# Two 64-column tiles for the in-chunk product, and an earlier second product of exponentials, in a chunked scan with a mixture of experts

**Profile.** The page is one execution under the profiler, slowest core; times in us unless marked ns, Lnnn a source line. Parts: engine busy times, 40 slices in busy tenths (PEclk is TensorE's granted clock), DMA queues, the critical chain, the costliest instruction groups (busy, mean ns, idle before and its releaser), DMA issues. The chain is left out here.

```text
span 2982.7 us, 56939 instructions
## 1 busy us (share of the span) xinstructions
PE 2599.7 (87%) x17932; PEld 2179.2 (73%) x17933; DVE 2235.0 (75%) x4151; ACT 1767.1 (59%) x3188; POOL 1750.8 (59%) x1484
## 2 busy tenths in 40 slices
PE   4408655999999999999999769999999999999997
PEld 3407544888788878887888658888888788888886
DVE  7797424878787878787878758787878787878786
ACT  2301214666666666666666556666666676766664
POOL 3291773666566656665666536665666566666664
PEclk9756787999999999999999979999999999999999
DMA  5500686000000000000000130000000000000001
GB/s 186 195 7 36 158 178 165 18 14 17 15 17 14 17 15 17 14 17 15 17 14 17 46 121 18 15 17 15 17 15 17 15 17 14 18 15 17 14 18 58
DMA packets 98274, 121.75 MB, mean 41 GB/s; under 512 B 13222, under 2 KB 75344, under 8 KB 97104
## 3 DMA queue, kind: packets, MB, share of 16 engines
q1 hardware_dynamic: 81900, 95.51, 10.0%
q0 software_dynamic: 10256, 13.11, 2.6%
q10 hardware_dynamic: 5780, 9.02, 1.0%
HBM read 83.38 MB, written 42.61 MB: 42 GB/s over the span
## 5 line engine op out<-in xcount | busy, mean ns | idle before, releaser
L1206 POOL TENSOR_TENSOR xdec<-xdt,gr 128x512 f32<-128x512 f32 x258 | 269.4, 1044 | 941.1 <-DVE xdt L1396 941.1
L1389 DVE SCALAR_TENSOR_TENSOR conv<-psX,gr,conv 128x256 f32<-128x256 f32 x1560 | 665.2, 475 | 74.4 <-ACT conv L1283 73.6
L1299 ACT ACTIVATE psSeg<-psSeg 128x512 f32<-128x512 f32 x520 | 302.7, 582 | 590.2 <-PE psSeg L1532 586.9
L1558 PEld LDWEIGHTS psYd<-xdt,dec 128*128 128x128 f32 x4096 | 501.5, 194 | 114.7 <-issue 114.7
L1558 PE MATMUL psYd<-xdt,dec 128*128 128x64 f32 x4096 | 490.1, 273 | 0.0
L1403 DVE TENSOR_TENSOR dec<-psSeg,CBT_e 128x512 f32<-128x512 f32 x520 | 354.9, 682 | 89.3 <-ACT psSeg L1299 89.3
L1444 DVE TENSOR_TENSOR acc<-acc,psSO 128x256 f32<-128x256 f32 x258 | 108.2, 419 | 361.6 <-PE psSO L1592 361.6
L1223 POOL TENSOR_TENSOR y<-y,zs 128x512 f32<-128x512 f32 x256 | 330.6, 1291 | 20.1
L1220 POOL TENSOR_TENSOR y<-y,xt 128x512 f32<-128x512 f32 x256 | 330.1, 1289 | 0.0
L1283 ACT ACTIVATE conv<-psX,gr 128x256 f32<-128x256 f32 x520 | 277.7, 562 | 25.9 <-PE psX L1509 16.8
L1509 PE MATMUL psX<-xn_hi,wx_hi 128*128 128x260 f32 x1048 | 225.4, 297 | 65.2 <-issue 64.4
(11 more groups left out here) (245 smaller groups left out, 5792.6 us busy)
## 6 DMA issues: line engine op xcount, KB each, us to landing
wgu<-in_L_ffn_w_gate_up SPq DMA_DIRECT2D x32, 256.0 KB, 3.1
wst<-in_L_attn_W_in ACTq DMA_DIRECT2D x16, 512.0 KB, 3.6
wst<-in_L_attn_W_out SPq DMA_DIRECT2D x16, 512.0 KB, 3.9
wst<-in_L_attn_W_in SPq DMA_DIRECT2D x16, 512.0 KB, 3.6
gr<-grp_dram SPq DMA_DIRECT2D x18, 272.0 KB, 2.8
grp_dram<-grp SPq DMA_DIRECT2D x1, 4352.0 KB, 14.9
odd_dram<-zrow SPq DMA_DIRECT2D x1, 4224.0 KB, 27.3
segL<-acs_dram SPq DMA_DIRECT2D x264, 12.0 KB
```

Source lines behind the costliest of these rows:

```text
L1206: nc.gpsimd.tensor_tensor(xdec[n % 2][:, :, :], xdt[n % 2][:, :, :], per_head(n, 2), ALU.mult).then_inc(xdec_ok, 1)
L1299: nc.scalar.activation(psSeg[:, :, :], psSeg[:, :, :], ACT.Exp).then_inc(exp_ok, 1)
L1389: nc.vector.scalar_tensor_tensor(cacc[q % 2][:, j, :], x_bank(G, q, j)[:, k:k + SEG], const(q, j, k), cacc[q % 2][:, j, :], ALU.mult, ALU. ...
L1558: mm = nc.tensor.matmul(psYd[:, h, :], dec[(n // SG) % 2][:, n % SG, h, :], xdt[n % 2][:, h, :], start=True, stop=True)
```

**Old kernel.**

- median of 3 runs: 2985.57 us (2980.98 to 2985.9)
- profiled execution: 2984.75 us, span 2982.7 us
- TensorE matmul busy: 2599.7 us, 87%
- TensorE weight load busy: 2179.2 us, 73%
- VectorE busy: 2235.0 us, 75%
- ScalarE busy: 1767.1 us, 59%
- GpSimd busy: 1750.8 us, 59%
- mean granted clock of TensorE: 0.943

**Reference program.**

```python
xdt = xc * dtc[..., None]                               # x scaled per token and head
seg = A_cs[..., :, None] - A_cs[..., None, :]
Lmat = jnp.where(tri, jnp.exp(seg), 0.0)
Y_diag = jnp.einsum('bcln,bcsn,bhcls,bcshp->bclhp', Cc, Bc, Lmat, xdt)    # the in-chunk product
states = jnp.einsum('bcln,bhcl,bclhp->bchpn', Bc, decay_states, xdt)
Y_off = jnp.einsum('bcln,bchpn,bhcl->bclhp', Cc, states_in, state_decay)
y = (Y_diag + Y_off) + x * D                            # then times silu(z), a norm, and @ W_out
```

**Patch.** Each matmul of the in-chunk product becomes two, one for the first 64 columns of the stationary operand with output partitions 0 to 63, one for the last 64 columns with output partitions 64 to 127. The moving operand is the same for both. On VectorE, in even steps, the second multiplication into `dec` is called ahead of the scaled x of the next step instead of behind the sum of y.

```diff
@@ VectorE, step(G, n)
                 tap_k(G, n + 4, 2)
                 tap_k(G, n + 4, 3)
+                if even:
+                    weigh(G, n + 2, 1)
                 x_dt(G, n + 1)
                 y_state(G, n)
                 y_sum(G, n)
-                if even:
-                    weigh(G, n + 2, 1)
                 state(G, n)
                 if even:
                     weigh(G, n + 3, 0)
@@ TensorE, in_chunk(G, n)
                 for h in range(GH):
                     if h % HH == 0:
                         need(pe, m_ok, 2 * at(G, n) + h // HH + 1)
-                    mm = nc.tensor.matmul(psYd[:, h, :], dec[(n // SG) % 2][:, n % SG, h, :], xdt[n % 2][:, h, :], start=True, stop=True)
+                    for t0 in (0, P // 2):
+                        mm = nc.tensor.matmul(psYd[t0:t0 + P // 2, h, :], dec[(n // SG) % 2][:, n % SG, h, t0:t0 + P // 2],
+                                              xdt[n % 2][:, h, :], start=True, stop=True)
                 mm.then_inc(yd_mm, 1)
```

**Effect.** The edit saved 4.6% of the run time.

| | before | after |
|---|---|---|
| median of 4 runs | 2985.74 us | 2849.32 us (2845.85 to 2853.91) |
| ratio | | 0.9543, 95% interval 0.9531 to 0.9554 |
| profiled span | 2982.7 us | 2848.9 us |
| granted clock, mean | 0.943 | 0.941 |

The kernel is 4.6% faster, 136 us. From the first to the last sum of y (L1420) the scan of the first sequence takes 1111.6 us where it took 1178.9, the second 1116.4 where it took 1183.2. The two scans lose 67.3 and 66.8 us, 134.1 us together; the profiled span fell by 133.8, so the whole gain lies in the scan.

What follows compares the result with a forecast made beforehand. The prediction took TensorE's nearly always busy queue to set the scan's pace until VectorE binds. From 2985 us it took off 77 for the tiles and 20 for VectorE's order: 2888 us, range 2780 to 3030.

Steps and rivals of the forecast that it cites:

- 77 us from the tiles: In-chunk product on two 64-column tiles: 0.3 us saved in each of 256 steps, 77 us off.
- 20 us from VectorE's order: Earlier second product of exponentials removes much of TensorE's 45.1 us of waits; with later state, 20 us gained net.
- The loads of 128 columns as the limit of the old product: In-chunk product: passes start 0.108 us apart, moving only 64 columns against a load of 128, so loads are the limit.
- Partial overlap: Likeliest case for the in-chunk product: tiles partly side by side, about 1.9 to 1.6 us, changes of shape included.
- changes of shape: Switching between full array and half tiles may empty the array twice a step, at 0.1 to 0.2 us each.
- full overlap (0.95 us): In-chunk product: if both tiles load and multiply side by side, it falls from 1.89 towards 0.95 us.
- All that TensorE saves passes to the end: Scan, 256 steps: TensorE's queue is nearly always busy, so its gains or losses reach the end until VectorE binds.
- The strongest way to slower: In-chunk product: no overlap, 2.2 us with emptying, 77 us more less 20, so 3042 us; slower overall 0.27.

**Why the prediction was right, and where its steps missed.**

The forecast was 2888 us, between 2780 and 3030, by 77 us from the tiles and 20 us from VectorE's order. The kernel takes 2849 us, 136 us less than before. The direction and the range held. The 77 us for the tiles came true by luck, as two errors cancel in them; the term for the order was too small by a factor of three, and that is where the 39 us come from by which the sum fell short.

**The main cause of the measured gain.** TensorE's queue sets the pace of the scan, and the change shortens that queue in two places. The in-chunk product takes 0.56 us less per step, because neighbouring matmuls on different halves of the array load and multiply side by side: with the same 64-column tiles run one half after the other, starts were 0.054 us apart instead of 0.030 and the kernel took 2966.58 us instead of 2849. And in even steps TensorE waits far less for VectorE's second product of exponentials: with that reordering alone the kernel took 2927.22 us, 62.5 us less than before. The reordering is also what lets the shorter product count in even steps; with the tiles alone the kernel took 2958.73 us, only 31 us less. So 62.5 us come with the order alone, and the tiles bring some 78 more once it is there (140 us, from a kernel before that took 2989.73 us beside these runs and 2985.74 beside the first).

TensorE's weight loads and the mean step, start to start of the in-chunk product, in the four traces:

| us | waits for `dec` ahead of the segment sums | waits for ScalarE's copy ahead of the turn of y | waits for the state ahead of the output projection | even step | odd step |
|---|---|---|---|---|---|
| before | 109.0 | 53.6 | 0 | 9.87 | 8.87 |
| tiles alone | 196.2 | 121.1 | 0 | 9.85 | 8.65 |
| order alone | 16.7 | 52.9 | 3.5 | 9.42 | 8.87 |
| both | 37.8 | 120.3 | 10.9 | 8.98 | 8.70 |

With both, 128 even steps at 0.89 us and 126 odd ones at 0.17 us are 135 us, the gain measured.

**The loads of 128 columns as the limit of the old product: right.** The forecast took this from starts 0.108 us apart with only 64 columns to move. With 64-column loads, one half after the other, starts are 0.054 us apart.

**Partial overlap, 1.9 to 1.6 us with the changes of shape in it: mis-sized.** The step that failed is the 0.3 us a step; the measured saving is 0.56 us, as 2.59 us between the matmuls on either side of the product became 2.03. The passes themselves fell from 1.89 to 1.15 us, near the full overlap (0.95 us) that stood in the forecast as the better case. The two changes of shape cost 0.10 us on the way in and 0.04 us on the way out, against an estimate of 0.1 to 0.2 us each. On the full array the first load of the product starts 0.42 us ahead of its first pass, with tiles it starts together with it. "Changing tiling mode (not just tile) drains the TensorE", says the Trainium skill (TensorEngine Tiling (Array Packing), section Key Properties), and that different tiles can load and multiply in parallel; this case's traces agree with both, the first at 0.14 us a step, the second at 0.030 against 0.054 us.

**All that TensorE saves passes to the end: wrong.** The forecast multiplied the saving by all 256 steps. At the measured 0.56 us that would be 143 us; about 78 came through, which is how a saving taken too small still gave the right total for the tiles. In even steps TensorE waited for VectorE ahead of the segment sums. With the tiles alone that wait grew in the step read from 0.55 to 1.11 us and the even step kept its length, 9.60 us after 9.61. VectorE's work from adding the output projection into `acc` to the end of that product of exponentials takes 5.97 us in one go, so an earlier TensorE only waits longer. With both parts the even step read falls from 9.61 to 8.71 us: 0.34 from the order (9.27 with the order alone) and 0.56 from the tiles. Not all even steps do so well: in chunks 8 and 10 they still take 9.23 and 9.39 us on average. Of the 37.8 us of waits for `dec` that are left, 12.0 us fall in these two chunks, 11.4 us in chunk 0, and 14.6 us where the two scans start, as before. The forecast added the two terms as if each were worth the same without the other.

**In odd steps most of the saving is lost.** The forecast had no such term. The turn of y waits there for ScalarE's copy of x out of `psT`, which comes behind a table load of 1.28 us and the silu of z: its loads wait 120.3 us for the copy in all where they waited 53.6, and in the step read the turn starts 0.05 us after the copy's end. The odd step falls by 0.17 us on average where the product saves 0.55. No run moved that copy, so what it would give back is not shown.

**VectorE's order, 20 us net: mis-sized by a factor of three.** The step that failed is the reading of the cost of the wait as at most the 45.1 us in the matmul's group, less something for the later state. The matmul group counts idle time from the modelled end of the matmul before, and gave 45.1 us for this wait; the weight loads of the same line waited 109.0 us for it. With the order alone, all idle time ahead of these loads fell from 124.5 to 66.0 us, 58.5 us less, and the even steps became 58 us shorter in all, next to the 62.5 us measured. The cost set against it, the output projection waiting for the later state, was small: 3.5 us in all with the order alone, 10.9 us in the changed kernel, where there was none before.

**The strongest way to slower, tiles that do not overlap: did not happen.** The forecast gave 3042 us for it, outside its own range. With the overlap prevented by the order of the matmuls, and the new order on VectorE, the kernel took 2966.58 us, still less than before: that product takes 0.20 us a step more than on the full array, not 0.3, and the kernel 39 us more than with the order alone, which the reordering outweighs.

**What to carry to other kernels.**

A wide f32 stationary operand against a short moving one can be bound by its load, as here with 128 columns loaded and 64 moved; splitting its columns in halves and alternating the halves brought 128 columns down from 0.108 to 0.060 us here, at 0.14 us for each entry and exit together, and the alternation is what pays. Before shortening work on the bounding engine, look for the next wait in its queue that another engine ends: time saved ahead of such a wait is lost until that wait is moved too, so the two edits have to be judged together. Read the price of a wait on TensorE from the starts, step against step and over all steps. The idle time of matmuls gave 45.1 us for a wait whose removal was worth about 60, and one step may be no mean: by the new order the even step read became 0.34 us shorter, the average one 0.45.

**What the runs showed of the hardware.**

- F32 passes on the same array tile with 64 columns loaded and 64 moved start 0.054 us apart; with 128 loaded and 64 moved, 0.108 us; alternating two 64-column tiles, 0.030 us; rotating four 32-column tiles, 0.014 us. Four tiles gained nothing over two, 2849.44 against 2849.32 us.
- 64 passes with their loads started within about 0.9 us, so a pass and its load can be issued within 0.014 us; 0.030 us is not that limit.
- A switch between the full array and column tiles cost 0.10 us in and 0.04 us out behind a running matmul. The first load of the product, which started 0.42 us ahead of its first pass on the full array, started together with it on the tiles.
